# A graph layer: layer norm without means, work moved off GpSimd and ScalarE, a projection chain started later

### What does this kernel compute?

```python
mask = (adj > 0.0)
xj_proj = x @ W1a
diff = x[:, :, None, :] - x[:, None, :, :]
h = relu(xj_proj[:, :, None, :] + diff @ W1b + b1)        # [b, j, k, 192]
hm = einsum('bjkh,bjk->bjh', h, mask)
deg = sum(mask, axis=-1)
y = x + hm @ W2 + deg[..., None] * b2
out = (y - mean(y)) / sqrt(var(y) + 1e-5)                 # over the 64 features
```

### What does the change do?

- Norm: W2 and b2 have their mean over the outputs taken off once, and x is added within the PSUM product as x_t times "centre" (0.5 on the diagonal, less 0.5/64), so z has mean zero. ScalarE's mean and shift and the second load of x go. x_t gets four buffers.
- GpSimd: the sums of relus are one instruction of 768 columns each, where there were two of 384; the last add of the lanes is dropped, and TensorE multiplies both halves ("half_l") with lane_t; the slot shifts go to VectorE.
- ScalarE: "empty" is 192 columns wide, broadcast in the read; D is laid out as four slots 256 apart (was two banks with two slots side by side).
- Order: transpose of x after chunk 1 (was 0), projection after 3 (was 2), taking the high part after 5 (was 3), with ScalarE's copies later to match; lane steps of TensorE and VectorE placed anew.

```diff
-    PICK_AT = ((1, 5), (1, 7), (2, 1), (2, 3), (2, 5), (2, 7), (3, 1), (3, 3), (3, 7), (4, 1))
+    PICK_AT = ((1, 5), (1, 7), (2, 1), (2, 3), (2, 5), (2, 7), (3, 1), (3, 3), (3, 7), (4, 3))
-        D = [psum(f"D{i}", [P, BANKS, 512], F32) for i in range(3)]
+        D = [psum(f"D{i}", [P, CS, APART], F32) for i in range(3)]
# GpSimd
-            def shift_slots(n, p):
...
             def add_pairs(b):
-                for part in (slice(0, 2), slice(2, 4)):
-                    nc.gpsimd.tensor_tensor(total[:, part], relu[:, 0, part], relu[:, 1, part], ALU.add).then_inc(added, 1)
+                nc.gpsimd.tensor_tensor(total[:], relu[:, 0], relu[:, 1], ALU.add).then_inc(added, 1)
             def add_third(b):
-                for part in (slice(0, 2), slice(2, 4)):
-                    nc.gpsimd.tensor_tensor(total[:, part], total[:, part], relu[:, 2, part], ALU.add).then_inc(added, 1)
+                nc.gpsimd.tensor_tensor(total[:], total[:], relu[:, 2], ALU.add).then_inc(added, 1)
             def add_lanes(b, q):
-                nc.gpsimd.tensor_tensor(half_l[:], relu[:, 3, 0:2], relu[:, 3, 2:4], ALU.add).then_inc(added, 1)
-                nc.gpsimd.tensor_tensor(acc_l[q][:], half_l[:, 0], half_l[:, 1], ALU.add).then_inc(added, 1)
+                nc.gpsimd.tensor_tensor(half_l[q][:], relu[:, 3, 0:2], relu[:, 3, 2:4], ALU.add).then_inc(added, 1)
# ScalarE, the loop over graphs
+                    take_relu(b, 1)
+                    set_u(b, q, 4)
                     if more:
                         copy_x_t(b + 1, p_next, gi_next)
-                    take_relu(b, 1)
-                    set_u(b, q, 4)
-                    if more:
-                        high_part(b + 1, 1 - q)
                     take_relu(b, 3)
                     set_u(b, q, 6)
                     if more:
-                        low_part(b + 1, 1 - q)
-                        empty_slots(b + 1, 1 - q, p_next, gi_next, n if gi_next else n + 1)
-                    if known_above(b, 1):
-                        moments(b - 2, q)
+                        high_part(b + 1, 1 - q)
                     take_relu(b, 5)
                     set_u(b, q, 8)
+                    if more:
+                        low_part(b + 1, 1 - q)
...
+                    if more:
+                        empty_slots(b + 1, 1 - q, p_next, gi_next, n if gi_next else n + 1)
+                    if known_above(b, 1):
+                        deviation(b - 2, q)
# VectorE
+            def shift_slots(n, p):
+                dve.wait_ge(slot_done, n + 1)
+                for s in range(1, CS):
+                    nc.vector.tensor_scalar(slot[p][:, s], slot[p][:, 0], -float(s), None,
+                                            ALU.add).then_inc(slots_done, 1)
...
-                        if later and (gi, c) == (1, 6):
                             compare_lanes(n + 1)         # now at (1, 4)
-                        if later and (gi, c) == (3, 4):
+                        if later and (gi, c) == (3, 8):
                             number_lane_slots(n + 1)
-                        if later and (gi, c) == (3, 8):
-                            pick_lanes(n + 1, 1 - p)
+                        if known_above(b, 0) and (gi, c) == (0, 1):
+                            pick_lanes(n, p)
# TensorE
+                for t in range(2):
+                    pe.transpose(pa[0:HH + 1, t * N:(t + 1) * N], acc[p][:, gi, t * HH:t * HH + HH + 1], ident[:])
+                    for s in range(2):
+                        last = pe.matmul(pa[0:HH, t * N:(t + 1) * N], half_l[q][:, s, t * HH:(t + 1) * HH], back,
+                                         start=False, stop=s == 1, skip_group_check=True)
...
-                pe.matmul(pv[:, 0:O], h_t[0:HH, 0:N], w2_top[:], start=True, stop=False)
+                pe.matmul(pv[:, 0:O], x_t[gi][0:F], centre[:], start=True, stop=False)
+                pe.matmul(pv[:, 0:O], h_t[0:HH, 0:N], w2_top[:], start=False, stop=False)
...
-                        if c == 0 and more:
+                        if c == 1 and more:
                             transpose_x(b + 1, p_next, gi_next, n if gi_next else n + 1)
...
-                        if c == 2 and more:
-                            project(b + 1)
                         if c == 3 and more:
+                            project(b + 1, gi_next)
+                        if c == 5 and more:
                             take_high(b + 1, 1 - q)
...
-                        if later and (gi, c) == (2, 7):
+                        if later and (gi, c) == (3, 4):
                             mask_lanes(n + 1, 1 - p)
-                        if later and (gi, c) == (3, 4):
+                        if later and (gi, c) == (3, 7):
                             count_lane_slots(n + 1, 1 - p)
```

More of the change, by code:

```diff
@@ L93, in gnn_layer @@
         w2_low = sb("w2_low", [HH + 1, O], F32)
+        w2_mean = sb("w2_mean", [P, 2], F32)
+        centre = sb("centre", [F, F], F32)
         eps = sb("eps", [P, 1], F32)
@@ L127, in gnn_layer @@
         scale = [sb(f"scale{p}", [P, 2 * G], F32) for p in range(2)]
-        x_t = sb("x_t", [F + 1, N], F32)
+        x_t = [sb(f"x_t{g}", [F + 1, N], F32) for g in range(G)]
         u = [sb(f"u{q}", [P, H], F32) for q in range(2)]
         uv = [sb(f"uv{q}", [P, 2, 2 * H], F16) for q in range(2)]
-        empty = sb("empty", [P, PER_BANK, H], F32)
+        empty = sb("empty", [P, H], F32)
         relu = sb("relu", [P, NA, CS, H], F32)
@@ L135, in gnn_layer @@
         half = sb("half", [P, 2, H], F32)
-        half_l = sb("half_l", [P, 2, H], F32)
-        acc_l = [sb(f"acc_l{q}", [P, H], F32) for q in range(2)]
+        half_l = [sb(f"half_l{q}", [P, 2, H], F32) for q in range(2)]
         acc = [sb(f"acc{p}", [P, G, H + 1], F32) for p in range(2)]
@@ L286, in batch @@
                     b, q = G * n + gi, gi % 2
-                    if gi == 0 and among(1, n, NB):
-                        load_x(n + 1, 1 - p)
+                    if gi == 3 and among(2, n, NB):
+                        load_x(n + 2, p)
                     if gi == 0 and among(2, n, NB):
                         load_adj(n + 2, p)
-                    if gi == 2 and among(1, n, NB):
-                        load_res(n + 1, 1 - p)
                     if known_above(b, 1):
@@ L428, in take_relu @@
                 act.wait_ge(D_ready, C * b + c + 1)
[L429 to L432, removed]
+                wait(act, added, ADDS * (b - 1) + (1, 1, 2, 4)[k])
+                nc.scalar.activation(relu[:, k], D[buffer(c)][:, :, 0:H], ACT.Relu).then_inc(relu_done, 1)
             def copy_x_t(b, p, gi):
                 act.wait_ge(x_t_ready, b + 1)
-                wait(act, uv_ready, b)
-                nc.scalar.activation(x_t[:], pa[0:F + 1, 0:N], ACT.Copy,
+                wait(act, y_ready, b - 3)
+                nc.scalar.activation(x_t[gi][:], pa[0:F + 1, 0:N], ACT.Copy,
                                      scale=scale[p][0:F + 1, gi:gi + 1]).then_inc(x_t_done, 1)
@@ L454, in empty_slots @@
                 wait(act, sum_done, ND * (b - 1) + 1)
-                nc.scalar.activation(empty[:], u[q][:].unsqueeze(1).to_broadcast([P, PER_BANK, H]), ACT.Relu,
-                                     scale=fewer[p][:, gi:gi + 1]).then_inc(empty_done, 1)
+                nc.scalar.activation(empty[:], u[q][:], ACT.Relu, scale=fewer[p][:, gi:gi + 1]).then_inc(empty_done, 1)
             def copy_h_t(b):
@@ L461, in copy_h_t, with deviation @@
                 nc.scalar.activation(h_t[:], pa[0:HH + 1, 0:2 * N], ACT.Copy).then_inc(h_t_done, 1)
-            def moments(b, q):
+            def deviation(b, q):
                 act.wait_ge(z_done, b + 1)
[L465 to L470, removed]
+                nc.scalar.activation(scrap[:], z[q][:], ACT.Square, accum_out=sq_sum[:]).then_inc(sq_done, 1)
                 act.wait_ge(sq_done, b + 1)
+                wait(act, rstd_done, b)
                 nc.scalar.activation(std[:], sq_sum[:], ACT.Sqrt, bias=eps[:], scale=1.0 / F).then_inc(std_done, 1)
@@ L523, in batch @@
                         copy_lane_t(n + 1, 1 - p)
+                    if later and gi == 3:
+                        copy_mask_l(n + 1)
+                    if more:
+                        empty_slots(b + 1, 1 - q, p_next, gi_next, n if gi_next else n + 1)
+                    if known_above(b, 1):
+                        deviation(b - 2, q)
                     if more:
@@ L555, in _ @@
             nc.vector.tensor_scalar(quarter_b[:], ident[:], -1.0 / CS, None, ALU.mult).then_inc(const, 1)
-            dve.wait_ge(const, 9)
+            nc.vector.tensor_scalar(centre[:], ident[0:F, 0:F], 0.5, -0.5 / F, ALU.mult, ALU.add).then_inc(const, 1)
+            dve.wait_ge(const, 10)
             nc.vector.tensor_reduce(pad[0:F + 1, 0:1], w_uv[:], AX.X, ALU.max,
@@ L680, in add_relu @@
             def add_relu(c, q, with_, op=ALU.add):
[L681 to L685, removed]
```

(48 more changed lines are left out.)

85 lines of the change are left out of this document (28 added, 57 removed).

### Where does the old version spend its time?

How to read it: one execution, slowest core, us unless ns; L and a number is a source line. 1 busy time by engine, 2 the same in 40 slices (tenths; PEclk the granted TensorE clock), 3 DMA queues, 4 the chain that set the end, 5 groups by cost and what they waited for, 6 DMA issues and landing times.

```text
span 1642.4 us, 43854 instructions
## 1 busy us (share of the span) xinstructions
PE 1391.7 (85%) x12999; PEld 1130.0 (69%) x12999; DVE 1302.5 (79%) x1965; ACT 1431.1 (87%) x2913; POOL 1504.1 (92%) x1457
## 2 busy tenths in 40 slices
PE   5888888888888888888888888888888888888786
PEld 3776767767766767767776767776767677676675
DVE  6787788888888888887887888888888888878663
ACT  3887988988998889989889989889989889898787
POOL 3998999999999999999999999999999999999796
PEclk9999999999999999999999999999999999999998
DMA  1000000000000000000000000000000000000000
GB/s 36 4 17 18 14 17 17 7 17 17 14 17 8 16 17 14 17 17 7 17 17 14 18 16 7 17 18 13 17 18 7 17 18 14 16 11 14 7 8 6
DMA packets 69678, 23.72 MB, mean 14 GB/s; under 512 B 52995, under 2 KB 69508, under 8 KB 69508
## 3 DMA queue, kind: packets, MB, share of 16 engines
q1 hardware_dynamic: 69508, 21.13, 5.2%
HBM read 16.93 MB, written 4.19 MB: 13 GB/s over the span
## 4 chain that ended last, share of the span: by engine, by line
PE 32%; ACT 22%; POOL 21%; issue 20%; DVE 3%; ACTq 1%; POOLq 1%; DVEq 0%; SPq 0%; DMA 0%
PE D L909 17%; ACT relu L430 8%; POOL half_l L363 6%; POOL total L357 4%; PE pa L872 4%; PE D L900 3%; ACT D L422 3%; POOL slot L339 3%; POOL half L374 2%; POOL half L372 2%; ACT empty L455 2%; ACT u L444 2%; ACT uv L448 2%; DVE run L681 2%; ACT scrap L469 2%
## 5 line engine op out<-in xcount | busy, mean ns | idle before, releaser
L909 PE MATMUL D<-uv,pick 128*128 128x192 f16 x9216 | 934.2, 247 | 69.1 <-ACT D L422 38.2
L909 PEld LDWEIGHTS D<-uv,pick 128*128 128x128 bf16 x9216 | 762.3, 98 | 206.3 <-issue 92.3
L681 DVE SCALAR_TENSOR_TENSOR run<-D,run 128x768 f32<-128x768 f32 x512 | 487.9, 953 | 235.5 <-PE D L909 234.2
L422 ACT ACTIVATE D<-u 128x768 f32<-128x768 f32 x640 | 518.1, 813 | 32.7 <-DVE run L681 11.1
L430 ACT ACTIVATE relu<-D 128x768 f32<-128x768 f32 x512 | 410.1, 801 | 31.0 <-PE D L909 28.1
L357 POOL TENSOR_TENSOR total<-total,relu 128x384 f32<-128x384 f32 x256 | 303.8, 1207 | 34.5 <-ACT relu L430 26.7
L351 POOL TENSOR_TENSOR total<-relu 128x384 f32<-128x384 f32 x256 | 298.9, 1188 | 30.7 <-ACT relu L430 22.9
L664 DVE TENSOR_SCALAR pick<-slot 128x2048 bf16<-128x2048 bf16 x256 | 266.5, 1042 | 6.6 <-POOL slot L339 6.0
L363 POOL TENSOR_TENSOR half_l<-relu 128x384 f32<-128x384 f32 x128 | 191.3, 1495 | 2.5 <-ACT relu L430 2.5
L681 DVE SCALAR_TENSOR_TENSOR run<-D,empty 128x768 f32<-128x768 f32 x128 | 122.2, 955 | 67.1 <-PE D L909 64.9
L374 POOL TENSOR_TENSOR half<-half,run 128x384 f32<-128x384 f32 x128 | 144.3, 1128 | 10.0
(11 more groups left out here) (135 smaller groups left out, 1879.5 us busy)
## 6 DMA issues: line engine op xcount, KB each, us to landing
adj_in<-in_adj_dram SPq DMA_DIRECT2D x32, 256.0 KB, 2.9
x_in<-in_x_dram SPq DMA_DIRECT2D x32, 128.0 KB, 2.2
x_res<-in_x_dram SPq DMA_DIRECT2D x32, 128.0 KB, 2.2
out_dram<-y SPq DMA_DIRECT2D x128, 32.0 KB, 1.5
w1a<-in_L_gnn_W_dram SPq DMA_DIRECT2D x1, 48.0 KB
w1b<-in_L_gnn_W_dram SPq DMA_DIRECT2D x1, 48.0 KB
w_top<-in_L_gnn_W_dram SPq DMA_DIRECT2D x1, 24.0 KB
w_low<-in_L_gnn_W_dram SPq DMA_DIRECT2D x1, 24.0 KB
```

The costliest lines, as they stand in the source:

```text
L422: nc.scalar.activation(D[buffer(c)][:, :, 0:PER_BANK * H].rearrange("p b (s h) -> p b s h", s=PER_BANK), u[q][:].unsqueeze(1).unsqueeze(1) ...
L681: return nc.vector.scalar_tensor_tensor(out=running(q), in0=D[buffer(c)][:, :, 0:PER_BANK * H], scalar=0.0, in1=with_, op0=ALU.max, op1=op)
L909: last = pe.matmul(d[:, k, s * H:s * H + H], one_hot, uv[q][:, t, H:2 * H], start=False, stop=not alone and s == PER_BANK - 1 and t == 1, ...
```

### How fast was the old version?

| what | value |
|---|---|
| time, median of 3 runs | 1643.47 us (1642.17 to 1645.41) |
| profiled execution, its time / its span | 1644.2 us / 1642.4 us |
| TensorE (PE) busy, weight loads beside it | 1391.7 us (85%), 1130.0 us (69%) |
| VectorE (DVE) busy | 1302.5 us (79%) |
| ScalarE (ACT) busy | 1431.1 us (87%) |
| GpSimd (POOL) busy | 1504.1 us (92%) |
| granted TensorE clock, mean | 0.992 |
| GpSimd, the two halves of the first and second sum of relus (L351, L357) | 298.9 us, 303.8 us |
| GpSimd, shifting slots (L339, 96 instructions) | 97.0 us |
| ScalarE: mean (L466), shift (L476), "empty" (L455) | 31.1 + 24.2, 36.7, 77.3 us |
| DMA | 14 GB/s mean |

### What was predicted before the run?

TensorE was taken to bound the kernel once the other engines were relieved: 1643.5 - 115 - 25 of idle time + 70 of new products = 1573 us, 8 in 10 between 1538 and 1612.

### What happened to the run time?

Slower: a run takes 1.3% more time than it did.

The changed kernel takes 1664.96 us (1662.19 to 1667.07) beside 1643.59 us: the ratio is 1.0128, with a 95% interval of 1.0114 to 1.0141. It is slower by 1.3%, where 1573 us had been forecast. The profiled execution has a span of 1663.9 us.

The account below looks back on a forecast made before the run.

Parts of the forecast that it names:

- 140 us of idle time: TensorE's waits: 115 us before lane matmuls and the taking of the high part, about 25 before the gathering matmuls, would go.
- 70 us of work: On TensorE: three new fp32 products per graph, two with the lane transpose, one with "centre", add 0.55 us per graph.
- The rival of the prediction: TensorE at chunk 0: the later x, projection, high, low chain costs some 0.7 us per graph; about 1665 us; slower 0.05.
- The waits named for the lane steps: TensorE before the lane matmuls: 47.7 and 53.8 us idle, in the 131 us of which 115 would go.
- The wait before the taking of the high part: TensorE: 29.3 us idle there, in the 131 us of which 115 would go, with inputs earlier or issue later.
- The 69.1 us before the gathering products: TensorE's idle time before the gathering matmuls, read as waiting for ScalarE; about 25 us of it would go.
- TensorE's own work would set the pace: Time near TensorE's work, 1391.7 + 70 = 1462 us, with some 110 us of issue and hand-over left.
- GpSimd and ScalarE were relieved: GpSimd falls from 11.75 to about 9.8 us per graph, ScalarE loses about 0.9; both end with slack.
- ScalarE's wait for the projection: On ScalarE: most of the 88.3 us wait goes, as the copy comes a relu and a setting later.
- VectorE was to gain 0.3 us per graph: On VectorE: the slot shifts add about 0.3 us per graph, and it stays under 11 us.

### Why was the prediction wrong?

The prediction said 1573 us, as TensorE, being the fullest of the engines once the others were relieved, would lose 140 us of idle time and gain 70 us of work. The kernel took 1665.0 us instead of 1643.6.

**The main cause: a stall at the loop's back edge, which the prediction did not have at all.** The change lengthens TensorE's loop body from 2292 to 2388 instructions, and in blocks of 256 its last block then holds 84 instead of 244. At each of 13 jumps back TensorE stands still for 2.2 to 2.6 us, waiting for nothing that another engine makes, and after ten of them its granted clock is 0.50 for about 3 us. With only never executed code taken out of that body (to 2196 instructions, 148 in the last block), the changed kernel took 1626.9 us, 38 us less and 1.0% faster than the kernel before. With never executed code added to the kernel before, to the same 2388 instructions, that took 1698.0 us instead of 1643.4. That the short last block is the condition, and not the length, is shown by a longer body yet (2548, 244 in the last block), which took 1633.5 us, and by one of 2132 (84 in the last), which took 1661.8 us and fell to 1633.8 when padded to 2196. The Trainium skill ("Runtime: NRT & Kernel Launch", section "Instruction fetch mechanics") has a taken branch whose target isn't in the window wait for a fetch; by that rule every jump here would stall, for each body is longer than the 2048 instructions that it gives TensorE. The traces agree with the fetch, and not with a stall at every jump: bodies of 2196, 2292 and 2548 instructions have none. The packets of the instruction queue show the late block. At the jumps that stall, the last 16 KB packet starts at most 1.2 us before TensorE has run out of work, and TensorE goes on 1.8 to 2.0 us after it has landed; at the others it has landed at least 2.8 us before TensorE's last product ends. The code asks for a hint of the jump at the top of the body (hint_back_edge). Which block the late packet holds, and why it comes so late when the last block is short, isn't shown.

**What the change gave apart from the stall.** The kernel with the shortened body is 16.5 us faster than the kernel before. 7.4 us of that are two gaps of TensorE, of 3.7 us each, where the kernel before enters and leaves its loop, and which the shortened one doesn't have. Two batches took 99.37 us before and 98.86 after; over 16 pairs that is 8 us, an estimate of all that the relieved engines and the new order gave, where 70 us had been forecast.

**The rival of the prediction hit the time, not the cause.** It said 1665 us, with TensorE waiting at chunk 0 since the chain of x, projection, high and low part would end late. That chain was in time: the presets and "lane" steps were done 1.9 us before TensorE went on, at the jump, and the time was gone when the code was shortened. That two numbers agree shows nothing.

**TensorE's work was undersized.** Three new fp32 products per graph were put at 0.55 us per graph, 70 us. The busy time rose from 1391.7 to 1480.7 us, 89 us or 0.69 us per graph (read from the kernel with the shortened body, whose trace has every record; that of the changed kernel lacks 93). Two of the three products came back out when the last add of the lanes was given back to GpSimd: TensorE's work fell by 47 us (products whose records one of the two traces lacks are left out of both), which is two thirds of 70, as estimated. That leaves about 42 us for the single product with "centre", where a third of 70 is 23.

**The idle time was oversized.** It was to fall by 140 us. With the shortened body, without the stall, it fell from 250.7 us (1642.4 - 1391.7) to 145.5 (1626.2 - 1480.7), by 105. The waits named for the lane steps did go (47.7 us to nothing, 53.8 to 1.0). The wait before the taking of the high part did not (29.3 to 35.2 us), since the copies that it waits for moved back as far as it did. The 69.1 us before the gathering products had been read as waits for ScalarE, 25 us of which would go; only 38.2 us were, and they rose to 45.7, while the gaps behind nothing that the profile shows fell from 27.7 to 5.9 us. 19 us more work and 35 us less idle time saved make up the 54 us between 1573 and 1626.9.

**That TensorE's own work would set the pace was the wrong step of the steady part.** With the last add of the lanes given back to GpSimd and TensorE's work down by 47 us, at the same length of the body, the kernel took 1633.8 us, 7 us more. A plain graph (from one transpose of x to the next, in the middle of a batch) took 12.0 us in either. It is set by ScalarE, which from the relu of chunk 5 on works 5.25 us in a row until it has preset chunk 1's buffer, and the change moved the low part, "empty" and the deviation into that stretch. Moving the deviation out again made plain graphs faster (12.02 to 11.50 us) and the kernel not (1630.7 us), since the waits in the other half of a batch rose by 30 us, about what had been won: those for "mask_l" by 13.9 us, the low part by 9.2, "mask" by 6.9.

**What was right:** GpSimd and ScalarE were relieved as said or more. GpSimd's 768-column sums took 234.4 and 264.3 us for the two halves' 298.9 and 303.8, its work per graph fell from 11.75 to 9.08 us (9.8 was forecast), and ScalarE's wait for the projection went from 88.3 to 1.7 us. These two engines were then busy for 70% and 79% of the span, and the slack went unused. VectorE was to gain 0.3 us per graph and lost work instead (1302.5 to 1227.3 us): the slot shifts took it 22.0 us, where they had taken GpSimd 97.0, and its "pick" instructions fell from 469.3 to 404.5 us.

### What carries over to other kernels?

When a change adds or takes away instructions in a long loop, look at the start of each pass in the trace, not only at what is executed: a gap put down to "issue" that comes once per pass, and a new count of packets in the instruction queue, mean that the loop's length is part of the change; the times of the packets show whether one came late. Test it with code that is never executed, in both directions, and keep the length of the body fixed when you compare anything else. And relieving an engine that is 92% busy is worth only what the chain through the buffers gives: sum one graph's waits in order, and a batch's, before summing engines.

### What did the runs show of the hardware?

- Never executed instructions cost 54.6 us of 1643.4: 96 more in TensorE's loop body, with a jump back every 99 to 104 us, gave stalls of 3.3 to 3.9 us.
- Whether a jump back stalls went by how much of the last block of 256 instructions the body fills: 84 stalled (bodies of 2132 and 2388), 148 and 244 didn't (2196, 2292, 2548). At the 39 stalled jumps TensorE went on 1.8 to 2.0 us after an instruction packet landed. Where between 84 and 148 it turns wasn't tried.
- After a stall of 2.5 us TensorE's granted clock was 0.50 for about 3 us, in which 16 products of 192 columns took 2.74 us instead of 1.49; that is 1.25 us on top of the wait. The clock fell so after ten of thirteen such stalls; after three of them (2.18, 2.23 and 2.37 us) it stayed at 1.00.
- GpSimd's add of 768 columns took 1.83 and 2.07 us in the mean; two adds of 384 took 2.38 and 2.41 us in the kernel before, beside a busier VectorE.
